# Two-layer graph attention on 8 cores: eight swapped tiles in every head group, adjacency rows in a buffer of their own, second layer's weights split at other places, last slots reordered

## The diff under test

It does four things. (1) The wide group is gone: in every group but the very last, VectorE swaps eight tiles and TensorE turns eight, and the weighing keeps one set of slots. (2) The adjacency rows get a buffer of their own. In the second unit they are loaded at its start. (3) The raw weights of the second layer (pieces 6, 7, 8) are loaded in the first unit (6) and the second (7, 8), and split before `find_live_rows`, before `att_lo_part` and after it; the last split no longer waits for the normalized rows. (4) In the last unit the side jobs, the last row statistics and norms, the weighing of the last group but one, and the late work of the last group have other slots, and ScalarE copies eleven of the last group's sixteen turned tiles instead of seven (VectorE five instead of nine).

```diff
--- before.py
+++ after.py
@@ -60,45 +60,41 @@
         ("x", "next", 3, 29), ("k", "next", 0, 33), ("q", "next", 0, 37), ("q", "next", 1, 40), ("k", "next", 1, 46),
         ("v", "next", 3, 46)],
     (1, 1): [
-        ("q", "own", 2, 1), ("n", "post", 0, 13), ("k", "own", 2, 16), ("n", "post", 1, 18), ("n", "post", 2, 25),
-        ("n", "post", 3, 27), ("m", "own", 0, 42), ("m", "own", 1, 42)],
+        ("q", "own", 2, 3), ("n", "post", 0, 14), ("k", "own", 2, 16), ("n", "post", 1, 20), ("n", "post", 2, 24),
+        ("n", "post", 3, 26), ("m", "own", 0, 41), ("m", "own", 1, 45)],
 }
 SPLIT_ATTENDED = ((13, 14, 15), (8, 12, 14))
 BIAS_SLOTS = (37, 39, 45, 47)
-NORM_SLOT = 39
+NORM_SLOT = 38
 MEAN_AT = ((24, 25, 28, 28), (19, 21, 25, 27))
 NORMED_AT = ((26, 27, 29, 30), (20, 23, 26, 28))
-NORMED_SLOT = 41
+NORMED_SLOT = 39
 WEIGH_AT = (6, 10, 11)
-WIDE_WEIGH_AT = (6, 12, 14)
-EARLY_SLOT = 4
-LAST_WEIGH_AT = (4, 8, 9)
-LATE_AT = (41, 43)
-LATE_COPY_AT = (41, 45)
+LAST_WEIGH_AT = (5, 8, 9)
+LATE_AT = (40, 43)
+LATE_COPY_AT = (41, 43)
 DVE_LAG = 1
-LAST_ON_ACT = (33, 36, 39, 40, 42, 45, 47)
-EARLY_STATS_AT = (44, 45)
-WIDE = (1,)
+LAST_ON_ACT = (35, 36, 38, 39, 40, 41, 42, 44, 45, 46, 47)
+EARLY_STATS_AT = (46, 47)
 class Unit:
@@ -140,11 +136,6 @@
     return G * (B * unit.layer + unit.graph) + g
-def is_wide(unit, g):
-    return nth_group(unit, g) in WIDE
 def bank(unit, t):
     return (SLOTS_OF_UNIT * (B * unit.layer + unit.graph) + t) % BANKS
@@ -153,9 +144,6 @@
 def place(unit, t):
     g, wave = t // (GH * C), t // GH % C
-    if is_wide(unit, g):
-        h = (t + (1, 2, 0, 3)[wave]) % GH
-        return g, wave // 2 * 2 + (wave + h) % 2, h
     return g, wave, (t + wave // 2 * 2) % GH
@@ -167,32 +155,23 @@
 def swapped_on_dve(unit, t):
     g = t // (GH * C)
-    return moves(unit, g) and t % GH < (3 if is_wide(unit, g) else 2)
-def swap_slot(t):
-    return t if t % GH in (0, 2) else t - 1
-def swapped_chunks(unit, g, h):
-    if is_wide(unit, g):
-        return slice(1, C) if h < 2 else slice(0, C - 1)
+    return moves(unit, g) and t % GH < 2
+def swapped_chunks(h):
     return slice(0, 2) if h < 2 else slice(2, C)
-def turned_chunks(unit, g, h):
-    if is_wide(unit, g):
-        return slice(0, 1) if h < 2 else slice(C - 1, C)
+def turned_chunks(h):
     return slice(2, C) if h < 2 else slice(0, 2)
 def run_of_swapped(unit, t):
     g, chunk, h = place(unit, t)
-    chunks = swapped_chunks(unit, g, h)
+    chunks = swapped_chunks(h)
     return (chunks.stop - chunks.start) * h + chunk - chunks.start
@@ -203,8 +182,6 @@
     if not moves(unit, g):
         n = t - GH * C * g
         return (None, n - 3 * GH) if n >= 3 * GH else (region, n)
-    if is_wide(unit, g):
-        return None, h
     return (None, 2 * h + chunk - 2) if h < 2 else (region, 2 * GH + 2 * (h - 2) + chunk)
@@ -257,7 +234,7 @@
         ident = sb("ident", [P])
         raw = sb("raw", [G * D])
-        adj_raw = raw[:, 0:2 * N].rearrange("p (c n) -> p c n", c=2)
+        adj_raw = sb("adj_raw", [2, N])
         w_hi = sb("w_hi", [3, G, D], F32R)
         w_lo = sb("w_lo", [3, G, D], F32R)
         wo_hi = sb("wo_hi", [G, D], F32R)
@@ -285,7 +262,7 @@
         minus_s = sb("minus_s", [HELD, GH, N])
         probs = minus_s
         turned_probs = sb("turned_probs", [C, GH, P])
-        moved_probs = sb("moved_probs", [C, 3 * GH, C, HD])
+        moved_probs = sb("moved_probs", [C, 2 * GH, C, HD])
         swapped = sb("swapped", [2, C, 3 * GH, C, HD])
         minus_max = sb("minus_max", [2, C, H])
         sums = sb("sums", [2, C, H])
@@ -422,8 +399,7 @@
             if is_last(unit) and g == G - 2:
                 return LAST_WEIGH_AT
-            its_slots = WIDE_WEIGH_AT if is_wide(unit, g) else WEIGH_AT
-            return (EARLY_SLOT, *its_slots[1:]) if nth_group(unit, g) + 1 in WIDE else its_slots
+            return WEIGH_AT
         def key(kind, unit, i):
             return kind, unit.layer, unit.graph, i
@@ -535,7 +511,7 @@
             def load_adj(unit, half):
                 if bias_out.begun(unit, 2 * half):
                     sp.wait_ge(bias_out.sem, bias_out.at(unit, 2 * half))
-                sp.dma_start(adj_raw, nodes(adj, unit)[:, 2 * half:2 * half + 2, :]).then_inc(raw_loaded.sem, DMA)
+                sp.dma_start(adj_raw[:], nodes(adj, unit)[:, 2 * half:2 * half + 2, :]).then_inc(raw_loaded.sem, DMA)
             def load_xin(graph):
                 sp.dma_start(x_rows[:, graph], nodes(x, Unit(0, graph))).then_inc(xin_loaded[graph].sem, DMA)
@@ -569,10 +545,10 @@
                 sp.wait_ge(swap_out.sem, swaps_until(unit, GH * C * (g + 1)))
                 if o_ready.begun(unit, 2 * g):
                     sp.wait_ge(o_ready.sem, o_ready.at(unit, 2 * g))
-                runs = slice(0, (3 if is_wide(unit, g) else 2) * GH)
+                runs = slice(0, 2 * GH)
                 for a in range(C):
                     for kq in range(C):
-                        sp.dma_start(moved_probs[HD * kq:HD * kq + HD, a, runs].rearrange("p r c q -> p (r c q)"),
+                        sp.dma_start(moved_probs[HD * kq:HD * kq + HD, a].rearrange("p r c q -> p (r c q)"),
                                      swapped[HD * a:HD * a + HD, parity, kq, runs].rearrange("p r c q -> p (r c q)"))\
                             .then_inc(moved[parity].sem, DMA)
@@ -586,26 +562,22 @@
                 if starting:
                     sp.wait_ge(v_placed.sem, v_placed.at(own, G))
                     sp.dma_start(xT_next_raw, features(x_turned[1])).then_inc(xT_next_loaded.sem, DMA)
+                if nxt is not None:
+                    load_adj(nxt, 0)
                 if switching:
-                    sp.wait_ge(bias_out.sem, bias_out.at(own, C))
-                    load_raw_weight(6)
-                elif nxt is not None:
-                    load_adj(nxt, 0)
+                    load_raw_weight(7)
                 move_group(own, 0)
                 if starting:
                     sp.wait_ge(w_pool_out.sem, 4)
                     load_xin(1)
                     load_vectors()
+                    load_raw_weight(6)
                 if switching:
-                    load_raw_weight(7)
                     load_raw_weight(8)
                 move_group(own, 1)
                 if post is not None and post.layer:
                     store(post)
                 if nxt is not None:
-                    if switching:
-                        sp.wait_ge(w_pool_out.sem, 7)
-                        load_adj(nxt, 0)
                     load_adj(nxt, 1)
                 move_group(own, G - 1)
@@ -665,8 +637,7 @@
                 raw_rows, to = adj_raw[:, c % 2, :], bias[:, c, :]
                 before = unit.before()
-                last_wave = c // 2 * 2 + 1 if is_wide(before, G - 1) else c
-                covered = GH * (WAVES - C + last_wave + 1)
+                covered = GH * (WAVES - C + c + 1)
                 if maxed.begun(before, covered):
                     pool.wait_ge(maxed.sem, maxed.at(before, covered))
                 if c == unit.layer == unit.graph == 0:
@@ -754,16 +725,18 @@
                     pool.wait_ge(vectors_loaded.sem, 4 * DMA)
                     pool.tensor_scalar(bq_col[:], bq_col[:], q_scale[1], None, ALU.mult).then_inc(setup_scaled.sem, 1)
                 elif post.layer == 0:
+                    if switching:
+                        split_weight(6)
                     find_live_rows(post)
                     pool.wait_ge(v_placed.sem, v_placed.at(own, G))
                     for g in range(G):
                         spread_inverse(post, g)
                     if switching:
-                        split_weight(6)
+                        split_weight(7)
                     for g in range(G):
                         att_lo_part(post, g)
                     if switching:
-                        split_weight(7)
+                        split_weight(8)
                 else:
                     add_residual(post, range(C))
                 if post is not None and post.layer == 0:
@@ -772,8 +745,6 @@
                 elif post is not None:
                     invert_deviation(post, 0, C, 1)
                 if switching:
-                    pool.wait_ge(normed.sem, normed.at(post, C))
-                    split_weight(8)
                     add_output_bias(own)
                 if nxt is not None:
                     for c in range(C):
@@ -963,8 +934,6 @@
             def turned_of(unit, g, kc, h):
-                if is_wide(unit, g):
-                    return turned_probs[:, kc, h]
                 if h < 2:
                     return turned_probs[:, kc, 2 * h:2 * h + 2].rearrange("p r q -> p (r q)")
                 return swapped[:, nth_group(unit, g) % 2, kc, 2 * GH + 2 * (h - 2):2 * GH + 2 * (h - 1)]\
@@ -977,20 +946,20 @@
                 wait_for_seat("o", unit, g)
                 for kc in range(C):
                     for h in range(GH):
```

(15 more changed lines are left out.)

## The program it belongs to

```python
def layer0(x, adj):                       # weights given as (out, in)
    q, k, v = x @ Wq0.T, x @ Wk0.T, x @ Wv0.T + bv0      # split into 12 heads
    s = q @ k.T * 384 ** -0.5 + (adj + adj)
    s = where(any(s != 0, axis=-1), s, -inf)             # dead rows
    out = nan_to_num(softmax(s)) @ v
    return out @ Wo0.T + bo0

def layer1(x, adj):
    q, k, v = x @ Wq1 + bq1, x @ Wk1 + bk1, x @ Wv1 + bv1
    s = q @ k.T / sqrt(32) + beta * adj
    s = where(adj > 0, s, -9e15)
    return softmax(s) @ v

x = layernorm(x + layer0(x, adj))
x = layernorm(x + layer1(x, adj))
```

## Baseline

| | |
|---|---|
| time, median of 3 runs | 283.29 us (283.14 to 284.13) |
| profiled execution, its own time | 282.63 us |
| its span, slowest core | 280.8 us (cores 279.1 to 280.8) |
| TensorE (PE) busy | 263.4 us, 94% |
| VectorE (DVE) busy | 225.0 us, 80% |
| ScalarE (ACT) busy | 226.7 us, 81% |
| GpSimd (POOL) busy | 114.3 us, 41% |
| chain that ended last, by engine | PE 70%, ACT 7%, DVE 7%, issue 4%, DMA 4%, SPq 4% |

### Profiler output for the unedited kernel

One profiled execution on the slowest core, in us unless ns is written; L12 is line 12 of the kernel. 1 busy time (PEld: TensorE's weight loads), 2 busy tenths in 40 slices (PEclk: granted clock), 3 DMA queues, 4 the chain that ended last, 5 costly groups with the idle time before them and its releaser, 6 DMA issues.

```text
span 280.8 us, 6415 instructions; the slowest of 8 cores (279.1 to 280.8 us)
## 1 busy us (share of the span) xinstructions
PE 263.4 (94%) x2168; PEld 176.5 (63%) x2168; DVE 225.0 (80%) x591; ACT 226.7 (81%) x554; POOL 114.3 (41%) x106
## 2 busy tenths in 40 slices
PE   7999997999999999899999998999999999999990
PEld 7778673767575676577667546768657655545670
DVE  1293899997539899795698699977977889999893
ACT  4467997998769996687687989588978999989642
POOL 1299958120436742666557433121341402020142
PEclk9999999999999999999999999999999999999995
DMA  6965577699486474278047437208527509448113
GB/s 155 295 151 167 168 172 162 153 202 211 126 205 147 91 169 127 85 162 214 27 126 175 127 75 170 58 1 187 116 77 168 131 4 207 96 101 199 58 59 113
DMA packets 18688, 38.17 MB, mean 136 GB/s; under 512 B 4320, under 2 KB 10208, under 8 KB 18656
## 3 DMA queue, kind: packets, MB, share of 16 engines
q1 hardware_dynamic: 17712, 37.18, 53.8%
q10 hardware_dynamic: 944, 0.59, 0.8%
HBM read 12.06 MB, written 1.57 MB: 49 GB/s over the span
## 4 chain that ended last, share of the span: by engine, by line
PE 70%; ACT 7%; DVE 7%; issue 4%; DMA 4%; SPq 4%; POOL 2%; ACTq 0%; DVEq 0%
PE ps_work L818 25%; PE ps_s L943 14%; PE ps_work L952 13%; PE ps_work L993 7%; PE ps_work L980 6%; ACT minus_s L1099 4%; SPq L575 4%; DMA oT<-in_L_gnn_Wk_dram 3%; DVE swapped L1220 2%; DMA raw<-in_L_gnn_Wq_dram 2%; ACT turned_probs L1106 1%; POOL w_lo L644 1%; DVE stats L1301 1%; PE ps_work L859 1%; POOL w_hi L642 1%
## 5 line engine op out<-in xcount | busy, mean ns | idle before, releaser
L1099 ACT ACTIVATE minus_s<-minus_s,minus_max 128x512 f32<-128x512 f32 x192 | 137.3, 717 | 16.1 <-DVE minus_max L1200 15.5
L1200 DVE CUSTOM_DVE_ANT_0 minus_s<-ps_s,bias 128x512 f32<-128x512 f32 x192 | 123.1, 682 | 28.7 <-PE ps_s L943 22.1
L1220 DVE STREAM_TRANSPOSE swapped<-minus_s 128x512 f32<-128x512 f32 x92 | 60.2, 687 | 3.3 <-ACT minus_s L1099 3.3
L952 PE MATMUL ps_work<-ident,minus_s 128*128 128x128 f32 x384 | 58.2, 279 | 4.9 <-ACT minus_s L1099 2.7
L952 PEld LDWEIGHTS ps_work<-ident,minus_s 128*128 128x128 f32 x384 | 42.9, 140 | 31.2 <-issue 17.0
L943 PE MATMUL ps_s<-k_sb,q_sb 32*128 32x512 f32 x384 | 58.1, 639 | 0.1
L1099 ACT ACTIVATION_READ_ACCUMULATOR minus_s<-minus_s,minus_max 128x1 f32 x192 | 37.1, 193 | 0.0
L1106 ACT ACTIVATE swapped<-ps_work 128x512 f32<-128x512 f32 x45 | 26.5, 588 | 4.7 <-PE ps_work L952 4.6
L1106 ACT ACTIVATE turned_probs<-ps_work 128x512 f32<-128x512 f32 x44 | 25.9, 589 | 1.8 <-PE ps_work L980 1.8
L679 POOL TENSOR_SCALAR bias<-raw 128x512 f32<-128x512 f32 x8 | 15.5, 1935 | 21.7 <-DMA raw<-in_adj_dram 13.3
L943 PEld LDWEIGHTS ps_s<-k_sb,q_sb 32*128 32x128 f32 x384 | 16.8, 183 | 9.8 <-issue 6.0
(11 more groups left out here) (107 smaller groups left out, 380.5 us busy)
## 6 DMA issues: line engine op xcount, KB each, us to landing
moved_probs<-swapped SPq DMA_DIRECT2D x160, 128.0 KB, 2.4
raw<-in_adj_dram SPq DMA_DIRECT2D x7, 512.0 KB, 3.9
moved_probs<-swapped SPq DMA_DIRECT2D x16, 192.0 KB, 4.1
x_rows<-in_x_dram SPq DMA_DIRECT2D x2, 768.0 KB, 7.9
out_dram<-x_rows SPq DMA_DIRECT2D x7, 192.0 KB, 1.9
moved_probs<-in_x_turned_dram SPq DMA_DIRECT2D x3, 256.0 KB, 5.1
scratch<-in_x_turned_dram SPq DMA_DIRECT2D x1, 768.0 KB, 5.1
moved_probs<-in_L_gnn_Wv_dram SPq DMA_DIRECT2D x1, 576.0 KB, 9.4
```

What stands on the lines that cost most here:

```text
L952: mm = pe.transpose(to[:, P * kc:P * kc + P], probs[:, t // GH % HELD, t % GH, P * kc:P * kc + P], ident[:])
L1099: act.activation(probs[:, t // GH % HELD, t % GH, :], minus_s[:, t // GH % HELD, t % GH, :], ACT.Exp, bias=minus_max[at], scale=-1.0, accu ...
L1200: dve.tensor_tensor_reduce(minus_s[:, t // GH % HELD, t % GH, :], ps_s[:, bank(unit, t), :], bias[:, chunk, :], -1.0, BIG, ALU.add, ALU.mi ...
L1220: dve.transpose(swapped[:, n % 2, :, run_of_swapped(unit, t)].rearrange("p k c q -> p c k q"), probs[:, t // GH % HELD, t % GH, :].rearran ...
```

## On the chip

Run time went up by 0.68%.

The changed kernel took 285.77 us (median of 4 runs, 285.24 to 285.91); the kernel before took 283.29 us beside it (median of three runs at 283.14 to 284.13; a fourth took 317.16 us, and with it the median is 283.71). The ratio is 1.0068, 95% interval 1.0042 to 1.0095: slower by 0.7% (0.9% by these medians), 2 to 2.5 us. The profiled execution took 285.82 us, against 282.63 before. The changed kernel was not run again beside them, so the times of the experiments are set against its 285.77 us from session to session.

A forecast was written before the change was run, and what follows sets the result against it. The prediction took TensorE to bound the stretches where the change acts. It summed +1.4 us for the wide group, 0 at the layer switch and -0.5 in the last slots to +0.9 us: 284.2 us, range 282.2 to 286.2.

The forecast's parts named there:

- the layer switch: 0 us: At the layer switch: separate buffers and an earlier bias gain 0 us, as TensorE is busy 20.00 of 20 us.
- four extra turned tiles: +2.4 us on TensorE, 1.0 us of it refilled, net +1.4 us: Wide group removed: sixteen more transposes cost TensorE 2.4 us; 1.0 of up to 1.5 us idle is refilled, net +1.4 us.
- The rival that the prediction named: Wide group: VectorE sets the pace, so four transposes fewer return all 2.4 us, and the tail half a microsecond: 282.4 us.
- the last slots: -0.5 us, as four copies go from VectorE to ScalarE: Last slots: four copies go from VectorE (busy 14.62 of 16 us) to ScalarE (11.21), an estimated -0.5 us.

## Review

### Why the prediction was right in side and range and wrong in its reason

The kernel took 285.77 us. The prediction said 284.2 us, slower, with a range of 282.2 to 286.2, so side and range hold, though it gave a slower kernel less chance (0.38) than a change within 0.5% (0.48), and where it added up +0.9 us the medians at full clock differ by 2.5. Its account of the slowdown doesn't: it expected the loss in the first unit and nothing at the layer switch, and it was the other way round. That the range holds is luck.

**Main cause.** The change removed, with the moved weight splits, the wait that kept GpSimd off VectorE's last normalization at the layer switch. GpSimd's addition of the output bias, 3.48 us, now begins 0.41 us before that normalization, and holds it until its own end: 3.29 us instead of 0.47. VectorE's maxima and ScalarE's exponentials and copies stand behind it, TensorE idles 2.1 us, and on four of eight cores it comes back at half clock. That stretch of four slots grew from 5.70 to 9.06 us (median of the cores; 8.4 to 8.6 on cores at full clock, 9.6 to 9.7 with the half-clock spell). With that one wait put back and the rest of the change kept, the stretch took 5.76 us and the kernel 283.53 us, in a later session, against 285.77 with it missing and 283.29 before the change. With the wait alone taken out of the kernel before, the stretch grew from 5.70 to 7.2 us, where a GpSimd instruction of 2.11 us met the normalization.

**Step "the layer switch: 0 us" (wrong).** The prediction saw TensorE busy 20.00 of 20 us at the switch and the bias waiting for VectorE, and concluded that new places for loads and splits cost nothing. The window that it read (123 to 143 us of core 1) begins 0.16 us behind the end of the normalization that the wait guarded (122.84 us), so the place itself was not in view. Loads and splits indeed cost nothing that the stretches show: with the wait back they are all still in their new places, and the stretch is as before (5.76 against 5.70 us). What it failed to do is ask what the dropped wait had kept apart. The diff shows it plainly: the last split and its wait are gone from in front of the addition, and the addition now follows directly on the last `rstd`, for which VectorE's normalization also waits. The addition starts as that `rstd` ends, and VectorE comes to the normalization 0.41 us later, behind one tile's maxima: they meet on all eight cores. A full TensorE is no protection against a new wait; its 2.1 us of idle time is new.

The step could have been made from the trace of the kernel before: the addition takes 3.5 us there, the normalization 0.47, and one normalization of the last unit, which meets a GpSimd addition of 1.28 us begun 0.44 us earlier, already takes 1.06. The rule it lacked is in the Trainium skill, "SBUF — State Buffer", section "Who interferes with whom": VectorE's second port pair into SBUF is GpSimd's only one, whichever of a GpSimd instruction and a VectorE instruction in a two-port mode, which `tensor_scalar` can enter, starts first has it for its whole length, and the other fully blocks. The runs agree for a GpSimd instruction that starts first. With GpSimd instructions of 1.00, 2.11 and 3.48 us running, each begun 0.41 us earlier, the normalization took 0.80, 1.91 and 3.29 us: it always ended 0.2 us after the GpSimd instruction.

**Step "four extra turned tiles: +2.4 us on TensorE, 1.0 us of it refilled, net +1.4 us" (wrong in size).** From the first unit's start to the second's first slot, the kernel took 66.50 us after the change and 66.63 before (medians of the cores); with the wide group alone taken away, 66.53. So the term of +1.4 us was really -0.1. In the 40 us around it TensorE was busy 38.24 us before and 40.00 after: the refill was 1.8 us, not 1.0. From the scores of slot 16 to the second unit's first, TensorE's busy time, with overlaps counted once, grew only 1.5 us (40.4 to 41.9), where 2.4 was expected from the pieces of the chain. Which of its instructions account for the missing 0.9 us I did not settle. The rival that the prediction named, that VectorE and not TensorE paces the wide group, holds for one place: VectorE was busy 4.00 of 4 us before a pause of 1.51 us in which TensorE waited for ScalarE's exponentials, and with eight swapped tiles the pause is gone. TensorE's idle time fell by 1.6 us in all. (The rival's 282.4 us is also lower than its own terms add up to: 283.3 with the 2.4 us given back and 0.5 off for the tail is 282.8.) No undisturbed pair of times of the two kernels shows this term: with the wide group alone taken away the kernel took 284.73 us over a range of 3.1 us.

**Step "the last slots: -0.5 us, as four copies go from VectorE to ScalarE" (size near, reason not borne out).** The last unit's first forty slots took 42.29 us instead of 43.13, -0.84 us, and as much with the last unit's slots alone changed. But 0.55 us of it lies between the scores issued at slot 32 and those at slot 40, where VectorE's busy time fell by only 0.2 us and ScalarE's rose by 0.1, and 0.23 us between slots 4 and 8, far ahead of the last group's copies. Behind slot 40 VectorE's busy time fell from 15.3 to 12.5 us (0.6 of it the hold in the last unit that is gone) and ScalarE's rose from 10.1 to 12.3 on one core, and yet the stretch stayed at 20.9 us (median of the cores). So it isn't shown that the copies bring anything; which of the other moved slots brings the 0.84 us wasn't separated.

**The sum.** By the medians of the stretches the change adds 3.4 us at the switch and takes 0.8 us at the end and 0.1 us in the first unit; 0.4 us more lies in the second unit's first 32 slots, where the same kernel's cores differ by 1 us and more (41.0 to 42.4 us before, 41.0 to 44.4 after). That gives 2.8 us; the profiled executions differ by 3.2 us and the medians of the times by 2.5 (2.1 with the run of 317.16 us counted). The predicted +0.9 us was +1.4 that was really -0.1, 0 that was really +3.4, and -0.5 that was really -0.8. It stayed within its range because two misses partly cancelled: luck, and not a right account.

### What to carry to other kernels

A wait that guards no data may still guard an engine. Before a wait between VectorE and GpSimd is dropped, or an instruction moved across it, look at what both engines run when it releases, above all where one instruction releases both; a plain `tensor_scalar` of 0.5 us can be held to the end of a GpSimd instruction. If they must overlap, cut the GpSimd instruction: with four of 1.00 us instead of one of 3.48 the stretch took 6.07 us instead of 9.06, 0.3 us more than with no hold. And find a small regression by the distances between fixed instructions of the two traces, on all cores, before reading any busy share: here five of six stretches agreed to 0.9 us or better and one held it all.

### What the runs showed of the hardware

- Not every VectorE instruction is held. Over running GpSimd instructions the maxima (one input from PSUM) stayed at 0.69 us, the 32x32 block transposes of 128x512 at about 0.7 and the row statistics at 0.56. The Trainium skill, "SBUF — State Buffer", in the same section, says that a VectorE instruction with at most one SBUF input outside the two-port modes doesn't contend; these durations agree. It says that one with two SBUF inputs does, against a GpSimd instruction that reads SBUF; here the record is mixed. In the changed kernel an addition of two SBUF tiles took 0.78 us instead of 0.43 where it met one of GpSimd's. In the kernel before, the masked bias (`scalar_tensor_tensor`, two SBUF inputs) took 1.20 us instead of 0.75 where a GpSimd instruction of 1.94 us began 0.04 us after it, but stayed at 0.75 over the last 0.5 to 1.1 us of another.
- In one execution a TensorE pause of 2.1 to 2.2 us came with 3.41 us at 1.2 GHz on four cores of eight (the clock fell between 0.3 us before TensorE's return and 0.2 us after it), and with none on three cores with a pause as long. It made the stretch 9.6 instead of 8.5 us. So the cost of one and the same stall differs by 1 us between cores.
- A third granted clock, 0.81, held for 158.8 to 159.8 us on four or six cores of the chip in three profiled executions. It began at 50.9 to 51.9 us, some 5 us behind TensorE's pause of 1.5 us in the wide group, but cores with the same pause kept the full clock beside them. On one chip all 19 executions of the two kernels with the wide group had cores with it (by their mean granted clock, 0.89), and none of 12 of the three without; on a second all 19 of three kernels, each with the wide group; in the first session neither the changed kernel nor three runs of the kernel before took over 286 us (a fourth took 317.16, its clocks not on record). Taking the wide group away went with 284.73 instead of 301.81 us on the first of these chips, far more than the 2 to 2.5 us that the change lost in the first session; the cause is open.
